# Attention groups in one stream: the probability scores run four items behind the maxima of the next group

**Trace summary.** The page is one execution under the profiler, slowest core; times in us unless marked ns, Lnnn a source line. Parts: engine busy times, 40 slices in busy tenths (PEclk is TensorE's granted clock), DMA queues, the critical chain, the costliest instruction groups (busy, mean ns, idle before and its releaser), DMA issues. The chain is left out here.

```text
span 2364.8 us, 48963 instructions
## 1 busy us (share of the span) xinstructions
PE 1779.9 (75%) x15020; PEld 1377.7 (58%) x15020; DVE 1432.4 (61%) x4297; ACT 1141.1 (48%) x2875; POOL 1021.7 (43%) x1792
## 2 busy tenths in 40 slices
PE   4889889888982898038988888888850699999900
PEld 3556566566652898025565665665540589999800
DVE  3566565565553776436576566575651577777778
ACT  1565545554540776015664454454410577777600
POOL 4232333433312466042234465465466266666600
PEclk9998887898885999568998788788865789999955
DMA  2000100100014665730001111111124666666588
GB/s 78 1 2 19 37 24 28 47 20 33 28 37 158 220 184 159 293 130 1 1 19 49 35 67 60 40 58 56 52 103 165 213 207 190 188 188 192 160 323 321
DMA packets 152511, 247.45 MB, mean 105 GB/s; under 512 B 22128, under 2 KB 114032, under 8 KB 152304
## 3 DMA queue, kind: packets, MB, share of 16 engines
q1 hardware_dynamic: 120816, 157.46, 20.7%
q0 software_dynamic: 31488, 87.20, 10.0%
HBM read 129.56 MB, written 115.02 MB: 103 GB/s over the span
## 5 line engine op out<-in xcount | busy, mean ns | idle before, releaser
L472 ACT ACTIVATE l_attn_probs<-psum 128x512 f32<-128x512 f32 x640 | 363.9, 598 | 353.5 <-PE psum L926 350.3
L1238 POOL DMA_INDIRECT slot_results<-l_slots_y,l_slots_to_row x368 | 360.3, 979 | 266.7 <-ACT l_slots_y L1267 140.8
L570 DVE TENSOR_REDUCE l_attn_neg_max<-psum 128x1 f32<-128x512 f32 (+2 forms) x768 | 360.0, 507 | 77.7 <-PE psum L906 58.5
L926 PE MATMUL psum<-l_attn_qT,l_attn_kT 52*128 52x512 f32 (+3 forms) x1024 | 338.9, 401 | 0.0
L370 POOL DMA_INDIRECT slot_rows<-l_attn_xr,l_keep_place_u x288 | 282.7, 982 | 109.9 <-issue 80.1
L906 PE MATMUL psum<-l_attn_kT,l_attn_qT 50*128 50x512 f32 (+3 forms) x1024 | 322.8, 412 | 0.0
L352 POOL TENSOR_TENSOR l_attn_q_stack<-l_attn_q_stack,all_ones 128x64 f32<-128x64 f32 x256 | 79.2, 310 | 498.7 <-ACT l_attn_k_stack L423 498.7
L565 DVE TENSOR_REDUCE l_attn_neg_max<-psum 128x2 f32<-128x512 f32 x128 | 87.9, 687 | 312.5 <-PE psum L906 312.5
L887 PE MATMUL psum<-all_mask_rows,all_mask_sel 64*128 64x128 bf16 (+2 forms) x1280 | 195.5, 249 | 59.4 <-DVE l_attn_neg_max L570 54.3
L887 PE MATMUL psum<-all_mask_rowsT,all_mask_sel 64*128 64x128 bf16 (+2 forms) x1280 | 213.9, 252 | 19.5 <-issue 16.7
L75 PE MATMUL psum<-l_slots_w_hi,l_slots_xT_hi 128*128 x672 | 213.5, 318 | 13.5 <-issue 12.2
(11 more groups left out here) (202 smaller groups left out, 4748.3 us busy)
## 6 DMA issues: line engine op xcount, KB each, us to landing
l_slots_xg<-slot_rows SPq DMA_DIRECT2D x368, 132.0 KB
l_combine_yk<-slot_results SPq DMA_DIRECT2D x80, 512.0 KB, 10.7
l_slots_w_lo<-w_experts SPq DMA_DIRECT2D x32, 320.0 KB, 4.4
x_mid<-l_attn_x SPq DMA_DIRECT2D x16, 512.0 KB
l_combine_x<-x_mid SPq DMA_DIRECT2D x16, 512.0 KB, 11.4
slot_rows<-l_attn_empty SPq DMA_DIRECT2D x50, 132.0 KB, 1.8
l_slots_w_lo<-w_experts SPq DMA_DIRECT2D x16, 384.0 KB, 4.9
slot_results<-l_slots_y,l_slots_to_row POOLq DMA_INDIRECT x368, 2.4
```

The source lines that it names most:

```text
L472: act.activation(probs[:, grp % 2, i, :], psum[:, PROBB + n % 3, :], ACT.Exp, scale=float(HD) ** -0.5).then_inc(probs_ready, 1)
L570: ins = dve.tensor_reduce(neg_max[:, t, head:head + 1], bank[:, col:col + w], X, ALU.max, negate=True)
L926: ins = pe.matmul(bank[:, col:col + w], stack_rows(kT, head, ROWS_ALL, t * P, (t + 1) * P), stack_rows(qT, head, ROWS_ALL, t * P, SEQ), st ...
L1238: pool.indirect_dma_start(keep.ys[0:NS * P + KC * NT * P], bass.IndirectOffsetOnAxis(to_row[:, n:n + 1], 0), y[:, n % YRING, :], None).the ...
```

**Old kernel.**

| what | before |
|---|---|
| time, median of 3 runs | 2362.79 us |
| the profiled execution's own time | 2366.74 us |
| its span | 2364.8 us |
| PE (TensorE) busy | 1779.9 us, 75% |
| DVE (VectorE) busy | 1432.4 us, 61% |
| ACT (ScalarE) busy | 1141.1 us, 48% |
| POOL (GpSimd) busy | 1021.7 us, 43% |
| PEclk in 40 slices of the span | 9998887898885999568998788788865789999955 |

**Task.**

```python
def attn(xn):                                 # both layers, causal; layer 0 adds an ALiBi bias
    q, k, v = heads(xn @ Wq + bq), heads(xn @ Wk + bk), heads(xn @ Wv + bv)
    probs = softmax(where(causal, q @ k.T / 4 + bias, -inf))
    return unheads(probs @ v) @ Wo + bo
def moe(xn):                                  # layer 0: 16 experts, 2 of them a token, and a shared one
    p = softmax(xn @ Wr.T)                    # layer 1: 32 experts, up to 8 of them a token
    top, idx = top_k(p, K)
    return sum_of_experts(xn, idx, weights(top))
x = x + attn(layernorm(x)); x = x + moe(layernorm(x))      # layer 0
x = x + attn(layernorm(x)); x = x + moe(layernorm(x))      # layer 1
```

**Change tried.** The order of work in the attention loop is laid out anew on all engines. The probability scores (and their exponentials) become one stream `s` over all groups that runs `LAG = 4` items behind the stream of the maxima, so at a group's start the items 0 to 3 of the next maxima stand beside the last four probability items of the group before. The transposes of the maxima come at item 1, and the stack transposes inside the group (`STACKS_AT`). The sixteen products with the values of group G-1 come as one block (`VALUES_AT`: item 7, 5, 5 or 5), where it was two blocks (4 and 12 products) of group G-2 with transposes between them. The items of the maxima have a new order (`max_item`). Context transposes, projection, normalisations and the router's steps are cut into smaller pieces and moved to other items; the router's logits and counts use the bank of the contexts (`CTXB`) instead of the work banks. The rows are transposed for the router of sequence `b - 2` in group 0 of `b`, formerly `b - 1` in group 3. On GpSimd the stack completion goes ahead of `power_r`, and each quarter of the scatters comes one group later, so three quarters instead of two are left for after the loop.

```diff
+        LAG = 4
+        STACKS_AT = ((4, 7), (6, 8), (4, 7), (5, 7))
+        VALUES_AT = (7, 5, 5, 5)
...
         def max_item(i):
-            if i in (0, 9):
-                head = i // 9
+            if i in (3, 5):
+                head = i // 5
                 return [(head, 1, 0, 2 * P), (head + 2, 1, 2 * P, 2 * P)]
-            head = (1, 0, 3, 2)[(i - 1) // 2]
-            return [(head, 3, 0, 4 * P)] if i % 2 == 1 else [(head, 0, 0, P), (head, 2, P, 3 * P)]
+            head, wide = {0: (0, True), 1: (0, False), 2: (1, True), 4: (1, False), 6: (2, True), 7: (2, False),
+                          8: (3, True), 9: (3, False)}[i]
+            return [(head, 3, 0, 4 * P)] if wide else [(head, 0, 0, P), (head, 2, P, 3 * P)]
...
+                    if not (last and grp >= 1):
+                        complete_stacks(G + 3, (grp + 3) % GROUPS)
                     if grp == 3 and not first:
                         power_r(b - 1)
-                    if not (last and grp >= 1):
-                        complete_stacks(G + 3, (grp + 3) % GROUPS)
-                    r = b - 2 if grp >= 2 else b - 3
+                    r = b - 2 if grp == 3 else b - 3
                     if r >= 0:
-                        scatter(r, (grp + 2) % GROUPS, GROUPS)
+                        scatter(r, (grp + 1) % GROUPS, GROUPS)
...
+            def exp_scores(s):
+                if s >= 0:
+                    act.wait_ge(scores_ready, s + 1)
+                    act.activation(probs[:, s // ITEMS % 2, s % ITEMS, :], psum[:, PROBB + s % 3, :], ACT.Exp,
+                                   scale=float(HD) ** -0.5).then_inc(probs_ready, 1)
...
-                    if grp == 0 and not last:
-                        row_stats(b + 1)
-                    if grp == 3 and not first:
-                        row_stats_r(b - 1)
+                    more = not (last and grp == 3)
                     for i in range(ITEMS):
-                        if not (last and grp == 3):
+                        if more:
                             row_maxima(b, G + 1, nxt, i)
+                        if grp == 0 and not last:
+                            if i in (0, 1):
+                                row_sums(b + 1, tiles[2 * i:2 * i + 2])
+                            if i == 2:
+                                row_stats(b + 1)
+                            if i in (3, 5):
+                                normalise(b + 1, tiles[i - 3:i - 1])
                         if grp == 0 and b >= 2:
                             if i == 4:
+                                transposed_lo(sem["rT_hi_ready"], (b - 2) * DC)
+                            if i == 6:
                                 shift_logits(b - 2)
+                        if grp == 1 and not last:
+                            if i == 0:
+                                transposed_lo(xT_hi_ready, (b + 1) * DC)
+                            if i == 3:
+                                qkv_free(b + 1)
+                            if i in (3, 4, 5, 6):
+                                copy_qkv(b + 1, i - 3)
+                        if grp == 1 and b >= 2:
+                            if i == 1:
+                                softmax_rows(b - 2)
+                            if i == 2:
+                                find_top(b - 2)
                             if i == 7:
-                                choose(b - 2)
+                                find_experts(b - 2)
                             if i == 8:
-                                mark_choices(b - 2)
-                        if grp == 1 and not last:
+                                copy_experts(b - 2)
+                        if grp == 2 and b >= 2:
+                            if i == 0:
+                                mark_choices()
                             if i == 1:
-                                transposed_lo(xT_hi_ready, (b + 1) * DC)
-                                dve.wait_ge(v_copied, b + 1)
-                            if i in (2, 3, 4, 5):
-                                copy_qkv(b + 1, i - 2)
-                        if grp == 1 and b >= 2 and i == 7:
-                            find_places(b - 2)
-                        if grp == 2 and not first:
+                                count_marks()
                             if i == 4:
+                                add_counts(b - 2)
+                            if i == 5:
+                                mark_places()
+                            if i == 7:
+                                find_places(b - 2)
+                        if grp == 2 and not first and i in (3, 6):
+                            norm_contexts(b - 1, i // 6)
+                        if grp == 3 and not first:
+                            if i == 0:
                                 transposed_lo(cT_hi_ready, (b - 1) * DC)
+                            if i in (3, 4):
+                                add_projection(b - 1, i - 3)
+                            if i in (5, 6):
+                                row_sums_r(b - 1, tiles[2 * i - 10:2 * i - 8])
                             if i == 7:
-                                add_projection(b - 1)
-                        if grp == 3 and not first and i in (1, 2, 3, 4):
-                            normalise_r(b - 1, i - 1)
-                    if not (last and grp == 3):
+                                row_stats_r(b - 1)
+                            if i in (8, 9):
+                                normalise_r(b - 1, 2 * i - 16)
+                                normalise_r(b - 1, 2 * i - 15)
+                    if more:
                         stack_maxima(nxt)
-                    if grp == 1 and not first:
-                        norm_contexts(b - 1, 0)
-                        norm_contexts(b - 1, 1)
-                    if grp == 0 and not last:
-                        normalise(b + 1)
-                    if grp == 3 and not first and not last:
-                        transposed_lo(sem["rT_hi_ready"], (b - 1) * DC)
...
-            def prob_scores(b, grp, i, first):
-                n = grp * ITEMS + i
-                if n >= 3:
-                    pe.wait_ge(probs_ready, b * NI + n - 2)
-                elif not first:
-                    pe.wait_ge(probs_ready, b * NI - (0, 2, 1)[n])
+            def prob_scores(s):
+                if s < 0:
+                    return
+                grp, i = s // ITEMS % GROUPS, s % ITEMS
+                if s >= 3:
+                    pe.wait_ge(probs_ready, s - 2)
                 pieces = prob_item(i)
-                bank = psum[:, PROBB + n % 3, :]
+                bank = psum[:, PROBB + s % 3, :]
...
-            def route_logits(r):
-                bank_free(0, "logits", r)
-                bank_free(1, "logits", r)
+            def route_logits(r, G):
+                for c in range(2):
+                    pe.wait_ge(work_read[c], free(c, "routed", r) + 1)
+                pe.wait_ge(ctxT_copied, G)
...
-                    weigh = not (first and grp < 2)
-                    values = (b if grp >= 2 else b - 1, G - 2, (grp - 2) % GROUPS)
+                    more = not (last and grp == 3)
                     ahead = not last or grp < 2
-                    if ahead:
-                        transpose_stacks(G + 2, 0)
-                    if weigh:
-                        weigh_values(*values, (0,))
-                    if ahead:
-                        transpose_stacks(G + 2, 1)
-                    if weigh:
-                        weigh_values(*values, (1, 2, 3))
-                    transpose_maxima(G, grp)
-                    if not (last and grp == 3):
-                        max_scores(G + 1, nxt, 0)
                     for i in range(ITEMS):
-                        if i + 1 < ITEMS and not (last and grp == 3):
-                            max_scores(G + 1, nxt, i + 1)
-                        if i == 0:
+                        if more:
+                            max_scores(G + 1, nxt, i)
+                        if i == LAG:
                             for c in range(2):
                                 pe.wait_ge(work_read[c], free(c, "max", G) + 1)
-                        prob_scores(b, grp, i, first)
-                        if grp == 0 and b >= 2 and i == 2:
-                            route_logits(b - 2)
-                        if grp == 1 and not last:
-                            if i == 0:
-                                pe.wait_ge(xn_ready, b + 2)
-                                transpose_rows(xn, "rows", b + 1)
-                            if i in (1, 2, 3, 4):
-                                make_qkv(b + 1, i - 1)
-                        if grp == 1 and b >= 2 and i == 5:
-                            count_choices(b - 2)
-                        if grp == 1 and not first and i in (8, 9):
-                            transpose_contexts(b - 1, i - 8)
+                        prob_scores(G * ITEMS + i - LAG)
+                        if i == 1:
```

(105 more changed lines are left out.)

216 lines of the change are left out of this document (118 added, 98 removed).

**Forecast.** TensorE was taken to set the pace in both attention stages, busy about 88% of them. 58 us of waits plus 12 us of clock less 16 us of scatters made 54 us less: 2309 us, range 2240 to 2366 us.

**Effect.** The kernel after takes 2474.1 us (median of four runs, 2465.5 to 2479.8), against 2363.2 us before: a ratio of 1.047, 95% interval 1.043 to 1.050. It is 111 us slower.

What follows compares the result with a forecast made beforehand.

Steps and rivals of the forecast that it cites:

- 28 for the contexts: TensorE's waits for the context transposes and low halves of layers 1 and 0: 28 of 34.5 us were to go.
- 25 for the maxima: TensorE's waits for a bank of the maxima, 50.7 us: half to go, 25 us, since VectorE still serves two banks in order.
- 5 for the low halves: TensorE's waits for the low halves of a transpose, 8.6 us: 5 us were to go.
- where the tighter order doesn't fit: New TensorE waits in the attention stages, given no size and set against the gain at the boundary between groups.
- the boundary of the groups: Between groups the lag avoids waiting for the maxima's transposes; little wait seen there, no size given, set against new waits.
- each VectorE step is now one short piece an item: VectorE's work in the attention loop is cut into short pieces; given as a reason that TensorE's waits shrink, 58 us less.
- The strongest way to the other side: VectorE's and GpSimd's in-order streams collide with TensorE's: 1.2 us in each of 64 groups, about 2398 us; slower at 0.13.
- The scatters at the end: End of layer 1's attention on GpSimd: later statistics and eight more scatters, less idle time, cost about 16 us.
- The clock: Granted clock in the attention slices: fewer gaps may raise it, 12 us gained, an estimate.
- removes no product and adds none: TensorE's products in the attention stages stay the same, so gain can only come from waits and the granted clock.

**Why the prediction was wrong.**

The forecast was a gain of 54 us to 2309 us, with 2240 to 2366 us as range; the kernel got 111 us slower, to 2474.1 us.

**The main cause.** TensorE works through a group of heads in ten items; in each it makes scores whose row maxima VectorE reduces, and other products (qkv, transposes) in two work banks that VectorE also reads. In the kernel before, TensorE issued the maxima of an item one item early, so VectorE had reduced them before the item's other products were done and read those banks at once. The change issues the maxima inside their own item and left them first in VectorE's program. Then VectorE waits for TensorE's maxima and TensorE waits for VectorE's reads: a qkv item took 4.25 us where it took 2.82 us, and each of the 56 qkv hand-overs has such a wait, 79.1 us in all where there was none. Two opposite repairs show it. With VectorE taking an item's other work ahead of the maxima, and nothing else touched, the kernel took 2317.5 us; with the lead of one item given back to TensorE, VectorE's maxima still first in an item, and the order of the maxima turned by one on both engines to keep TensorE's pairs of products together, it took 2327.1 us. TensorE's idle time in the two attention loops was 160.1 us before, 276.5 us after, and 168.3 and 163.5 us with the two repairs. The qkv copies alone, taken ahead of the maxima, brought the kernel to 2390.5 us and took away the whole 79.1 us that TensorE had waited for them.

The Trainium skill, "PSUM — Partial Sum Buffer", section "Engine vs sequencer instructions", says that VectorE's queue is strictly first in, first out. The trace of the kernel after agrees: the products of the first qkv bank ended at 418.45 us, and the copy of that bank began at 420.32, behind a reduction whose own input was not there until 419.7.

**Where the prediction failed.** The prediction counted waits that stood in the trace of before and asked which would shrink. It put 58 us on them (28 for the contexts, 25 for the maxima, 5 for the low halves), and set new waits "where the tighter order doesn't fit" at nothing, against an unpriced gain at the boundary of the groups. That last term is the step that failed. The new waits were 79.1 us for the qkv copies, which had no wait before, and 46.8 us more for the low halves (24.2 to 71.0 us in the loops). The contexts' waits did shrink, from 45.8 to 24.5 us, 21 of the 28 us forecast, and to 0.2 and 0.3 us in the two repaired kernels. The maxima's waits, of which half were to go, grew from 54.3 to 59.7 us. The premise behind the term, that each VectorE step is now one short piece an item, looked at the wrong thing: the size of a piece was not the matter but what stands ahead of it in VectorE's program, and when TensorE issues that. The diff shows both lines: `max_scores(G + 1, nxt, i + 1)` became `max_scores(G + 1, nxt, i)`, while `row_maxima` stayed at the head of VectorE's item.

**The strongest way to the other side** was named rightly in kind, in-order streams that collide, with 1.2 us in each of 64 groups and 2398 us as its time. In size it was short: it kept all 58 us of gains and added 77 us, where the idle time rose by 116.4 us, 1.8 us a group, with 21 us of gain already in it. At a chance of 0.13 for any slowdown it was held too unlikely.

**The scatters at the end** were to cost 16 us: GpSimd's work behind the loop 13 us later and eight more scatters, 10 us, less 7.47 us of idle time. GpSimd's last statistics came 4.6 us later behind the last probability product (34.4 against 29.8 us), and the stretch from there to the kernel's end grew by 2.3 us. The scatters began 3.5 us ahead of the last probability product where they had begun 5.3 us ahead, so the 13 us were 1.8 us. Seven scatters were added and not eight, since a sequence of layer 1 has 28 and not 32. Slow loops are not the reason: in the two repaired kernels the last statistics came 33.7 and 33.6 us after that product, and from it to the end it was 649.6 and 645.4 us, against 645.8 us before. The term was too large by 12 us or more.

**The clock** was to give 12 us. It took 4.9 us, no more than one execution differs from another; the granted share over the loops was 0.874 before and 0.880 after. In the run with VectorE's other work first it gave 39 us against the kernel before (122.9 against 162.3 us). So the direction was right for a schedule without the collision. The forecast of 2309 us is near the 2317.5 us of that run, but that is luck, since the sum is another: its idle time is 8 us above that of the kernel before, and the gain is 39 us of the clock and 17 us of busy time. The busy time is a gain of the change that the prediction had at nothing ("removes no product and adds none"), and the kernel after has it too (15.6 us). The new order of the maxima fits it: of the maxima products of 512 columns at full clock, 140 of 205 started together with a probability product before, and 201 of 201 after. No run has that order alone.

**The block of the values.** With the sixteen products spread over the items the kernel took 2431.4 us, 43 us less, with the waits for the maxima down from 59.7 to 36.6 us. That the block holds up the maxima and so VectorE fits the fall of that wait; why the clock's part fell as well (167.2 to 143.4 us) is open, and so is what the spreading brings once the main cause is gone.

**Open** remains a part of the 46.8 us more for the low halves. The lost lead explains about half: the two repairs brought the waits from 71.0 to 49.0 and 45.3 us, and not to the 24.2 us of the kernel before. GpSimd's late power explains little: with the scatters ahead of it these waits fell to 62.4 us, but the idle time in the loops did not change, and the kernel took 2468.3 us, a difference that the intervals do not set apart. The new places of the transposes in the items were not tried by themselves.

**What to carry to other kernels.**

When two in-order engines hand banks to each other item by item, write down for each item the order on both sides, and look at what stands ahead of each read. If the consumer's first task in an item is one that the producer has only just issued, all its later reads inherit that delay; let the producer run one item ahead, or let the consumer take the old banks first. A wait that is absent before a change says nothing of its size after one that takes away a lead, so price the reads that had no wait too.

**What the runs showed of the hardware.**

Two products of 50 and 52 rows in different halves of the array start 0.01 us apart and run together; in the same half the second starts 0.41 us later (for 512 columns at full clock). In the kernel after, all 201 such products of the maxima have a partner within 0.05 us; with the lead of one item alone none of 187 has, and for 179 of them the next probability product starts about 0.4 us later. Over the two loops the broken pairs added 115 us of busy time at full clock (950.9 to 1066.0 us), and the run that had them also had 51 us more for the clock. The Trainium skill, "TensorE: Matmul & The Clock Gate", Part 3, section "The mechanism", tells of such an overlap of tiles in different row groups; this trace agrees. What I had not expected is that the order of items alone decides it, and that a shift by one item would undo it, so that a run that took away 181 us of idle time gained only 32 us. With the order turned along, the same lead gained 147 us.

Less idle time did not always bring more clock: the run with the least of it in the loops (95.4 us) had the most time added by the lower level (218.4 us), and the one with the values spread had 243.4 us idle and only 143.4 us added, where the kernel before had 160.1 us idle and 162.3 us added. What decides it is not shown.
